# Recurrence, routing and experts as one stage: the router first, expert steps between recurrence products, outputs added by DMA

**Profiler page.** The page is one execution under the profiler, slowest core; times in us unless marked ns, Lnnn a source line. Parts: engine busy times, 40 slices in busy tenths (PEclk is TensorE's granted clock), DMA queues, the critical chain, the costliest instruction groups (busy, mean ns, idle before and its releaser), DMA issues. The chain is left out here.

```text
span 3672.8 us, 46449 instructions
## 1 busy us (share of the span) xinstructions
PE 3160.3 (86%) x16049; PEld 2444.9 (67%) x16049; DVE 1891.4 (51%) x3951; ACT 1250.5 (34%) x2773; POOL 1576.3 (43%) x1491
## 2 busy tenths in 40 slices
PE   2999999899999899999989999995988873087886
PEld 0778777687787777777778777774766662044443
DVE  6455555645555555555564555554644565811110
ACT  2444444334333434344333343343322311022221
POOL 3366666535455534454552545452132131033333
PEclk9999999999999999999999999996998886599998
DMA  5533232422212242122232221114022112199886
GB/s 163 171 118 107 84 118 102 151 99 78 83 58 75 95 152 87 58 75 87 84 119 103 75 87 58 65 36 147 30 80 92 49 46 70 33 270 246 246 247 172
DMA packets 208555, 396.33 MB, mean 108 GB/s; under 512 B 21072, under 2 KB 95696, under 8 KB 207696
## 3 DMA queue, kind: packets, MB, share of 16 engines
q1 hardware_dynamic: 194000, 357.87, 29.2%
q0 software_dynamic: 14336, 35.66, 4.6%
HBM read 290.08 MB, written 103.32 MB: 107 GB/s over the span
## 5 line engine op out<-in xcount | busy, mean ns | idle before, releaser
L749 POOL TENSOR_SCALAR probs<-probs,comb 128x512 f32<-128x512 f32 (+3 forms) x384 | 221.6, 586 | 1042.2 <-DVE comb L706 1042.0
L861 ACT ACTIVATE probs<-score_ps,neg_max 128x640 f32<-128x640 f32 (+7 forms) x512 | 374.4, 738 | 482.0 <-DVE neg_max L712 482.0
L712 DVE TENSOR_REDUCE neg_max<-score_ps 128x2 f32<-128x256 f32 (+7 forms) x256 | 347.4, 1357 | 116.2 <-PE score_ps L983 115.6
L754 POOL TENSOR_TENSOR probs<-probs 128x512 f32<-128x512 f32 (+3 forms) x384 | 384.2, 1015 | 10.7
L758 POOL TENSOR_TENSOR out_root<-out_root,neg_half 128x16 f32<-128x16 f32 x128 | 372.6, 2912 | 6.6 <-DVE out_root L689 6.6
L784 ACT ACTIVATE attT<-turn_ps 128x512 fp32r<-128x512 f32 (+3 forms) x384 | 189.1, 492 | 472.0 <-PE turn_ps L892 469.1
L614 DVE TENSOR_TENSOR layer_sum<-product_ps,layer_sum 128x512 f32<-128x512 f32 x384 | 263.2, 685 | 38.3 <-PE product_ps L61 32.6
L980 PE MATMUL score_ps<-keys_all,queries_all 64*128 64x512 f32 (+3 forms) x2304 | 276.8, 363 | 0.0
L601 DVE TENSOR_TENSOR attT<-turn_ps,attT 128x512 fp32r<-128x512 f32 (+3 forms) x384 | 213.0, 555 | 109.7 <-ACT attT L784 107.1
L659 DVE SCALAR_TENSOR_TENSOR hidden<-gate_tanh,product_ps 128x512 f32<-128x512 f32 x128 | 88.1, 688 | 298.4 <-ACT gate_tanh L826 298.4
L980 PEld LDWEIGHTS score_ps<-keys_all,queries_all 64*128 64x128 f32 x2304 | 186.6, 185 | 67.2 <-issue 30.7
(11 more groups left out here) (252 smaller groups left out, 7279.9 us busy)
## 6 DMA issues: line engine op xcount, KB each, us to landing
w_qk<-weights_split SPq DMA_DIRECT2D x48, 512.0 KB, 4.5
w_gate<-weights_split SPq DMA_DIRECT2D x48, 512.0 KB, 3.2
w_up<-weights_split SPq DMA_DIRECT2D x48, 512.0 KB, 3.6
w_down<-weights_split SPq DMA_DIRECT2D x48, 512.0 KB, 6.2
e_gate_up<-in_w_gate_dram SPq DMA_DIRECT2D x64, 384.0 KB, 4.0
e_gate_up<-in_w_up_dram SPq DMA_DIRECT2D x64, 384.0 KB, 5.4
e_down<-in_w_down_dram SPq DMA_DIRECT2D x64, 384.0 KB, 6.6
values_by_head<-hidden_split SPq DMA_DIRECT2D x32, 512.0 KB, 3.3
```

The source lines that it names most:

```text
L712: dve.tensor_reduce(nmax[:, i % 2, :], score_tile(i % NT), AX.X, ALU.max, negate=True)\
L749: pool.tensor_scalar(PR[:, r, 1, c], PR[:, r, 1, c], comb[:, i % 4:i % 4 + 1], 1.0, ALU.mult, ALU.mult)\
L754: pool.tensor_tensor(PR[:, r, 0, c], PR[:, r, 0, c], PR[:, r, 1, c], ALU.add).then_inc(s_comb, 1)
L861: act.activation(PR[:, i % 2, q, 0:(j + 1) * P], score_tile(j)[:, q, :], ACT.Exp, bias=nmax[:, i % 2, q:q + 1], accum_out=sums[:, i % 16, ...
```

**Old kernel.**

| | us |
|---|---|
| median of 3 runs | 3669.11 |
| lowest and highest | 3665.75, 3682.47 |
| the profiled execution, its own time | 3674.73 |
| its span in the trace | 3672.8 |

**Reference program.**

```python
# recurrence, over the 1024 tokens of each batch
r = silu(x @ Wr); f = sigmoid(x @ Wf); c = silu(x @ Wc)
def combine(a, b):
    fa, ca = a; fb, cb = b
    return fa * fb, fb * ca + (1.0 - fb) * cb
_, h = jax.lax.associative_scan(combine, (f, c), axis=1)
y = r * rmsnorm(h, ln_scale) @ Wo
...
# experts: each takes at most CAP tokens, the first in order of token
scores = softmax(xf @ router_w.T)
topk_w, topk_idx = top_k(scores, K); topk_w /= topk_w.sum(-1)
...
gate = einsum('ech,ehf->ecf', xb, w_gate); up = einsum('ech,ehf->ecf', xb, w_up)
yb = einsum('ecf,efh->ech', silu(gate) * up, w_down)
```

**Modification.**

`recurrence`, `routing` and `experts` become one function, `tail`, with one block. A planner (`schedule`) goes over a list of work (`stream`) with costs in us and writes a plan of 151 steps; every engine then walks the same plan. Steps 0 to 42 hold the head of every batch (normalise, store to `table`, turn, logits). Steps 43 to 86 hold all 24 gate products of the first recurrence turn (which takes the last batch, whose turned tiles are still there), eight of the second, and on DVE the routing, with scan operations between. In step 84 the slot numbers are turned, and with step 87 the 64 experts begin, one a step, with on the mean one and a half products of the recurrence in it. The other three batches' tiles are loaded again from `table` and turned again.

Other things change with it. The gates' weights no longer stay on the chip: they are split once, stored to `wsplit_d`, and loaded for each batch in pieces of two channel blocks. `layer0` writes straight into `out`; the recurrence's output is scaled on ACT into `Y` and added to `out` by POOL's accumulating DMA, two tiles at a time, in one chain with the experts' stores (`s_chain`, `link`). The output product of a tile waits for POOL's subtraction (`zsplit`). The scan works in place in `C` at growing steps. The sigmoid is made from a tanh on ACT and a scaling on POOL. The multiplication by the read gate goes from DVE to POOL. The experts' rings shrink (weights 2, rows 3, outputs 3, PSUM tiles 1 each), and their store stands two steps later.

```diff
+    XG = 3
+    TURNS = [batches - 1] + list(range(batches - 1))
...
+        RT, CO, MT, VT, MS = YP, XP, GU, XP, HP[:, FJ * P:FJ * P + 2 * NT]
...
+        def stream():
...
+                if o:
+                    yield ("sums", o - 1, 1), 0.9
+                    yield ("rms", o - 1), 0
+                    yield ("zsplit", o - 1, 0), 0
+                    yield ("zsplit", o - 1, 1), 0
+                    for t in range(NT):
+                        yield ("outp", o - 1, t), 2.7
+                        if t + 2 < NT:
+                            yield ("zsplit", o - 1, t + 2), 0
+                        if t % 2:
+                            yield ("yadd", o - 1, t // 2), 0
...
+                for e, items, scans, routes in plan:
+                    if e is not None:
+                        dve.wait_ge(s_xg[e % XG], 16 * (e // XG + 1))
+                        dve.tensor_copy(wt[:, e % 4:e % 4 + 1], xg[:, e % XG, D + e:D + e + 1]).then_inc(s_wt, 1)
+                    ahead = len(scans) // 3 if e is not None else 0
+                    for x in scans[:ahead]:
+                        scan(*x)
+                    if e is not None:
+                        dve.wait_ge(s_sg, e + 1)
+                        dve.tensor_tensor(hm[:, e % 2, :], sg[:, e % 2, :], GU[:, FE:2 * FE], ALU.mult).then_inc(s_hm, 1)
...
+                    if e is not None:
+                        dve.wait_ge(s_hp, e + 1)
+                        dve.tensor_copy(hT[:, e % 2, :], HP[0:FP, 0:FJ * P]).then_inc(s_hT, 1)
...
+                def scatter(n):
+                    pool.wait_ge(s_ys, n + 1)
+                    if link["expert", n]:
+                        pool.wait_ge(s_chain, 16 * link["expert", n])
+                    pool.indirect_dma_start(out, bass.IndirectOffsetOnAxis(slots[:, n:n + 1], 0), ys[:, n % 3, :], None,
+                                            compute_op=ALU.add).then_inc(s_chain, 16)
...
+                    if e is not None:
+                        if e >= 2:
+                            scatter(e - 2)
+                        if e + XG < E:
+                            gather(e + XG)
...
+                        if v[0] == "yadd":
+                            o, q = v[1:]
+                            pool.wait_ge(s_ppe, pp["outp", o, 2 * q + 1] + 1)
+                            if link[v]:
+                                pool.wait_ge(s_chain, 16 * link[v])
+                            pool.dma_start(tile_rows(out, TURNS[o], 2 * q, 2).rearrange("(t p) n -> p t n", p=P), Y[:, q % 2],
+                                           accum_op=ALU.add).then_inc(s_chain, 16)
...
+                for e, items, _, _ in plan:
+                    if e == 0:
+                        rows_in(0)
+                    if e is not None:
+                        gate_up(e)
+                    for v in items[:1]:
+                        item(v, turned)
+                    if e is not None:
+                        if e + 1 < E:
+                            rows_in(e + 1)
+                        if e:
+                            down(e - 1)
+                    for v in items[1:]:
+                        item(v, turned)
+                    means += sum(v[0] == "rms" for v in items)
+                    if e is not None:
+                        hidden_turn(e, means)
...
-    x2 = scratch("x_layer0", (T, D))
+    wsplit_d = scratch("gates_split", (KT, P, 6 * D))
     table = scratch("token_table", (T + P, ROW))
-    logits = scratch("router_logits", (batches, P, NT * E))
...
-        layer0(nc, x, wqk, wvT, woT, lam, w1T, w3T, w2p, ident, mask, v_d, split_d, x2, batches)
-    recurrence(nc, wr, wf, wc, wo, ln_scale, rwT, ident, x2, table, logits, out, batches)
...
+        layer0(nc, x, wqk, wvT, woT, lam, w1T, w3T, w2p, ident, mask, v_d, split_d, out, batches)
+    with nc.cleanup_on_exit():
+        tail(nc, wr, wf, wc, wo, ln_scale, rwT, ident, rev, pcol, w_gate, w_up, w_down, wsplit_d, out, table, out, batches)
```

More of the change, by code:

```diff
@@ new lines, in tail @@
+        s_rt, s_rows, s_co, s_lg = sem("logits"), sem("logit_rows"), sem("logit_cols"), sem("logits_kept")
+        s_top, s_rest, s_sel, s_sub = sem("top"), sem("rest"), sem("selected"), sem("shifted")
+        s_mt, s_revp, s_key, s_exp, s_sum, s_gate = (sem(n) for n in ("masks", "rev_made", "key", "exp", "sum", "gate"))
+        s_gst, s_drawn, s_left, s_mv, s_first = (sem(n) for n in ("gate_stored", "drawn", "left", "moved", "first"))
+        s_vt, s_slot = sem("slots_turned"), sem("slot")
@@ new lines, in tail, with route_ops @@
+        s_xg = [sem(f"e_xg{q}") for q in range(XG)]
+        s_chain = sem("added")
+        s_xp, s_eT, s_wt, s_gu, s_sg, s_hm = (sem("e_" + n) for n in ("xp", "xT", "wt", "gu", "sg", "hm"))
+        s_hp, s_hT, s_y, s_ys = (sem("e_" + n) for n in ("hp", "hT", "y", "ys"))
+        def route_ops():
+            for b in range(batches):
+                yield ("keep", b), 0.8
+                for i in range(NT + 1):
+                    yield ("top", b, i), 0.5
+                yield ("sel", b), 0.8
+                yield ("sub", b), 0.8
+                yield ("key", b), 0.9
+            for n in ("zsum", "mask", "topsum"):
+                yield (n,), 2.4
+            yield ("den",), 0.8
+            yield ("gate",), 2.4
+            for r in range(ROUNDS):
+                yield ("draw", r), 4.9 if r + 1 < ROUNDS else 2.4
+            for r in range(ROUNDS):
+                yield ("merge", r), 1.0
+            yield ("slot",), 1.5
@@ new lines, in tail @@
+        plan = schedule()
+        tt, pp, link = {}, {}, {}
+        for e, items, _, _ in plan:
+            if e is not None and e >= 2:
+                link["expert", e - 2] = len(link)
+            for v in items:
+                if v[0] in ("head", "turn"):
+                    tt[v] = len(tt)
+                if v[0] in ("proj", "outp"):
+                    pp[v] = len(pp)
+                if v[0] == "yadd":
+                    link[v] = len(link)
+        for n in (E - 2, E - 1):
+            link["expert", n] = len(link)
@@ L1393, in _ @@
+                for n in (E - 2, E - 1):
+                    scatter(n)
+                pool.wait_ge(s_chain, 16 * len(link))
             @block.scalar
```

1464 lines of the change are left out of this document (826 added, 638 removed).

**Forecast.** Routing was taken as bound by DVE, experts by the store chain, the recurrence as PE waiting for DVE. A ends at 2634, slots at 2838, C (610 + 15 + 60 + 26 = 711) at 3560, span 3573; median 3570, range 3470 to 3680.

**Effect.** Run time went down by 3.2%.

The changed kernel takes 3559.9 us in the median of four runs (3557.6 to 3563.6), the kernel before 3671.7 on the same chip: a ratio of 0.9682, 95% interval 0.9666 to 0.9699, 112 us less. The forecast was 3570. The profiled execution took 3558.2 us around a span of 3556.4, to be held against the forecast's span of 3573.

What follows compares the result with a forecast made beforehand.

Steps and rivals of the forecast that it cites:

- A: Router part for all four batches: 85 us plus 15 for splitting and storing weights, from 2533.5 to 2634.
- B: Routing on DVE beside products of the recurrence: 22 us, then 182 bound by DVE, slots at 2838.
- C: 64 expert steps with the rest of the recurrence between: PE work 610 us, with additions 711, from 2849 to 3560.
- The sums, 60 us: In C, 16 accumulating transfers chained with the stores: ten steps 6 us over PE's time (bounds 0 and 103).
- rival 3: The chain of stores and sums bounds all of C at 11.4 us a link; slower, 3770; chance 0.14.
- the rule weighed: Skill page's estimate for DMA issued by POOL: about 2.0 us plus bytes at 436 GB/s, 3.2 for a sum.
- DVE's overrun, 26 us: In C, three scans in steps without sums: DVE needs 37.5 us where PE needs 28.9, so 8.6 each.
- The eight steps without products, 15 us: In C, eight expert steps without recurrence products go at the store chain's pace, 1.85 us more each.
- The loads, 504 us of DMA time: In C, weights loaded again for each batch bring DMA time to 504 us in 711, hidden.
- The tail: Behind C: the last two stores at 5.55 us each and a copy of about 2, span 3573.
- sums land quickly (3510): Rival 1: sums in C land like a plain store, so the 60 us go; 3510, chance 0.22.
- DVE and POOL hold each other up (3645): Rival 2: 75 of POOL's 127 us in C fall on DVE's scans and are added; 3645, chance 0.14.

Runs made afterwards that it cites:

- e5_gap: Against the changed kernel: scans begin one step later, with about 9 us of passes per step, all ahead of the hidden tile; ratio 0.9591, 3524.5 us.
- e1_no_sums: Changed kernel without the 16 accumulating transfers that add the recurrence to the output, and without the waits on them; ratio 0.9589.
- e8_finish_early: Changed kernel with the recurrence's products spread over five steps fewer, so that the last four sums should come earlier; ratio 0.9704.

**Why the prediction was right, and where it was not.**

| step | forecast | measured |
|---|---|---|
| A: start, length (us) | 2533.5, 100 | 2525.8, 91 |
| B: end of A to the slots | 204 | 193.6 |
| slots to the first gate and up matmul | 10.8 | 11.4 |
| C: PE's work, PE's waits | 610, 101 | 630, 75 |
| behind C | 13 | 28 |
| span | 3573 | 3556.4 |

The sign, the cause and the size were right: three stages that ran one behind the other now run beside each other, and PE is busy for 0.89 of C. That the number came within 17 us has luck in it. The 27 us too many ahead of C and the 15 too few behind it partly cancelled, and C itself met its 711 (707) because PE's work was 20 us too short and its waits 26 too long.

*A.* The start is 7.7 us earlier, because I took it from the earlier trace rows, where the first tile waits 23.06 us for its normalised rows; in the changed kernel it waits 18.18, and the layer before ended some 3 us sooner. The weights were sized at 15 (bounds 5 and 30); 91 - 85 = 6.

*B.* The DVE-bound view held until 2760, with DVE busy for 113.4 of the 120 us before; then it was busy for 40.8 of 51. A scan was sized at 35 from the earlier trace rows; its passes take 26.8 (214 us for eight; 22.6 before, 181 for eight, so working in place costs 4 us a scan and not 2), and the rest of the 35 was gaps between passes, which the routing can fill. What that gave, waits of DVE took in part: 15.1 us for a product's cell and 10.6 for turned masks.

*C's work.* 20 us too few, and the cause is the clock: 64 experts at 4.99 and 95 products at 2.73 (the steps of 4.99 and 10.46), 64 matmuls of turned tiles at 9.6 us in all and the sums of squares (L2021) at 13 make some 602, below my 610; the rest of the 630 is matmuls at the lower clock (by the trace's records of the clock, 59 us of PE's busy time in C ran at 1.2 GHz, and half of that is lost). The four stretches around the first stall (2917.7 to 2950) show it in the column behind POOL:

```profile
2917.70:2928.00 10.30, 10.26 (x41) 6.95 (x39) 0.48 (x2) 2.55 (x6) 3.64 (x3) 1.00 0.99 285
2928.00:2935.70 7.70, 0.01 (x1) 0.01 (x1) 6.83 (x8) 0.59 (x1) 1.59 (x1) 0.74 0.80 221
2935.70:2940.00 4.30, 4.30 (x11) 2.63 (x12) 3.68 (x11) 0.00 (x0) 0.00 (x0) 0.67 0.02 4
2940.00:2950.00 10.00, 10.00 (x42) 7.22 (x41) 8.59 (x39) 2.70 (x5) 2.59 (x2) 1.00 0.68 174
```

PE idles for 7.7 us; the granted clock, 1.00 before (2.4 GHz), is 0.74 in the mean of the wait and 0.67 in that of the next 4.3 us, so part of them ran at 1.2 GHz, and the eight gate and up matmuls there take 3.7 us for 2.6. A long wait costs that on top; I had put each at its bare length. In steps with products only the forecast's 10.55 was right (10.46).

*The sums, 60 us.* The mechanism was right (POOL waits for the chain, and PE for the subtraction behind that), the term mis-sized: without the sums C is 14 us shorter, and 13 more go behind it. I had ten steps 6 us over PE's time; measured are five, 4 over. Of sixteen steps in which a sum is issued ten take 10.5 us or less. A sum's link, from its issue to the next store's, is 7.0 in the median, not 9.6: it lands after 6.1, and I had added the issue to a landing time that holds it (in rival 3's 11.4 too). A store lands after 5.1, not 6.0, so a step with a sum needs some 13 of the chain, not 16.6. That half of a sum's time is fixed was wrong too. By the rule weighed, the Trainium skill, DMA: Bandwidth & Descriptors, section Anatomy of one DMA — SWDGE (gpsimd) path, a sum is 3.2 us and one of 1 MB 4.4 (estimates from that page); the traces show 6.1 and 11.0, so it doesn't hold for accumulating transfers here.

*DVE's overrun, 26 us.* The place was right (the hidden tile stands behind the scan, and PE's transpose waits for it), the size right by luck (23.2 + 2.4 of waits). I had 8.6 a scan from DVE's load; a stall is 7.7 because six passes begin only when the step's last product is done, and `e5_gap` takes 15.6 of the 25.6 away with DVE's work unchanged.

*Not in the sum:* 20 us at the starts of output phases, where PE waits for the first subtractions with or without stores, and the 13 us of the sums of squares. The turned tiles are in it: 9.6 us of matmuls and 10.3 of waits where I had 25, waits included.

*The eight steps without products, 15 us.* These did not come: seven of them lie between two silus and take 38.7 us in all, 4.99 where nothing else stands in them, so there PE hardly waited for the chain. The stores fell behind instead, and one of them stands ahead of the subtraction that PE waits 8.1 us for in the next step (2.6 without stores).

*The loads, 504 us of DMA time.* The DMA share of 0.72 over 707 us is 509, and but for the turned tiles (5.7) and gathered rows (1.7) PE waited for none.

*The tail.* I counted two stores behind the last product; there are five, since sums stand four times among the shortest steps. That term is 15 us short. Without the sums 13 go (`e1_no_sums`), the same 13 as above; whether another order could save them stays open, since `e8_finish_early` didn't tell.

*The rivals.* That sums land quickly (3510) fell: they cost 26 to 34 us. That the chain bounds all of C (3770) fell: steps with two products and no sum run at PE's 10.46 where no other wait stands in them. That DVE and POOL hold each other up (3645) fell in size only. It is there, in DVE's queue and in POOL's at the same time (start, us, instruction):

```profile
3039.47 1.52 DVE L1559 TENSOR_TENSOR cell<-scan_diff,cell 128x128 f32<-128x128 f32 x1
```
```profile
3039.51 2.63 POOL L1802 TENSOR_TENSOR gated<-read_gate,gated 128x512 fp32r<-128x512 f32 x2
```

The same pass takes 0.38 where POOL is idle. But only 12 of 332 passes in C are held, each beside a subtraction, for 12.9 us in all where I had 75. As the Trainium skill, SBUF — State Buffer, section Who interferes with whom, says, the two exclude each other; the trace agrees, with 1.1 us on the mean lost at each meeting with a subtraction of 1.3. Beside POOL's power of 128x8 (L1798, 1.79 us from 3037.73) the passes keep their length, 0.37 and 0.29.

Of the signs that I named, slots near 2838 and landings near 8 failed, DVE at 0.9 held for two thirds of its stretch, sum steps near 16 for six of sixteen (13.1 to 16.4; one of the six stays at 16.0 without sums), and PE above 0.8 (0.89), a clock near full in C (0.94), steps of 10.6 and a chain that doesn't run through stores all the way held. Two signs of being wrong showed in part: DVE had gaps in B behind 2760, and eight steps without sums lasted over 12 us, three behind scans, two with turned tiles and three at the starts of output phases.

**What to carry to other kernels.**

Where a long run of small work shares a queue with short pieces that another engine waits for, cut the run to the gap that this engine leaves, and place it ahead of the first piece; moving one piece only handed the wait to the next here. Before a wait is moved out of an engine's way, list what else stands in that queue behind it: POOL's gathers took back more than its subtractions gained. Count for the end of the program how far the slowest chain is behind, not how long its last link is. And count a long wait of PE at more than its length: behind one of 7.7 us the granted clock was 0.67 in the mean of the next 4.3.

**What the runs showed of the hardware.**

An accumulating transfer into memory landed after 6.1 us for 512 KB and 11.0 for 1 MB, 107 GB/s for the added part, where I had expected half of the smaller one's time to be fixed. After a wait of PE of 7.7 us the granted clock was 0.67 over the next 4.3 us; two kernels with the same matmuls in C differed by 10 us in PE's busy time (623.0 and 613.3) at granted clocks of 0.96 and 0.97. A pass of POOL over 128x2048 took 1.9 us with constants (L1735) and 4.5 as a product of two tiles (L1794); I had put one price for each element, from one row.
